# Gating one chunk later, the last logits and counts among batch 2's down products, table entries read once a tile, row maximum over three quarters and one

## The diff under test

FIRST goes from 4 to 5 and REST from 2 to 3: FFN step k stands one chunk later in the queues of VectorE, ScalarE and GpSimd. TensorE computes the last batch's logits ahead of batch 2's down products, its logit rows and the counts inside them. Around the first expert tile, ScalarE's down copies and tanh stand ahead of a chunk's exponentials, and VectorE's two products ahead of its scans. TensorE reads the entries of the expert table once a tile, one step ahead. In the last stage the row maximum is taken over 1,536 and 512 columns instead of twice 1,024, and the third gelu goes ahead of the rounding of the tile before.

```diff
-    FIRST = 4
+    FIRST = 5
-    REST = 2
+    REST = 3
...  ScalarE
-                if z == NCH + 3:
+                if k == NT - 5:
+                    logit_copy(B - 1)
+                if k == NT - 1:
                     act.wait_ge(s_scat, 16 * NT)
                     act.wait_ge(s_stat, NU)
                     xe_load(0)
...
+                if k == NT:
+                    down_copy(NT - 2)
+                    down_copy(NT - 1)
+                    gate_tanh(NT)
                 if 4 <= k < NT and c == 0:
                     down_copy(k - 2)
+                if k == NT - 4:
+                    down_copy(k - 1)
...
                 if 0 <= k < NT and c == 0:
-                    logit_copy(k // 4)
-                    if k == NT - 4:
-                        down_copy(k - 1)
+                    if k < NT - 4:
+                        logit_copy(k // 4)
                     gate_tanh(k)
...
-                if z == NCH + FIRST:
-                    down_copy(NT - 2)
-                    down_copy(NT - 1)
-                if z == NCH + 2:
+                if k == NT - 2:
                     act.wait_ge(s_sq, 1)
...
-            gate_tanh(NT)
...  ScalarE, last stage
                     gelu(t, 1)
+                if t < NT:
+                    gelu(t, 2)
                 if t >= 1:
                     scale_2(t - 1, 0)
                 if t + 2 < NT:
                     scaled_1(t + 2)
-                if t < NT:
-                    gelu(t, 2)
...  TensorE
+            def counts():
+                pe.wait_ge(s_wsum, 1)
+                mm(MPS[:, 384:386], ones[:], wsum[:], start=True, stop=True)
+                pe.wait_ge(s_oh, 1)
+                mm(MPS[:, 128:256], upper, rt[:, 5, :], start=True, stop=True)
+                mm(MPS[:, 256:384], ones[:], rt[:, 5, :], start=True, stop=True).then_inc(s_cum, 1)
...
-                if c == 0:
+                if c == 0 and b < B - 1:
                     logits(b)
-                if k == NT - 4:
-                    down(k - 1)
-                    logit_rows(b)
...
                 if c == 3 and b < B - 1:
-                    down(4 * b, 4 * b + 1)
                     if b < B - 2:
-                        down(4 * b + 2, 4 * b + 3)
+                        down(4 * b, 4 * b + 1)
                     else:
-                        down(4 * b + 2)
+                        pe.wait_ge(s_yq, 4 * B)
+                        logits(B - 1)
+                        down(4 * b, amid=lambda: logit_rows(B - 1))
+                        down(4 * b + 1, amid=counts)
+                    down(4 * b + 2, 4 * b + 3)
...
             pe.wait_ge(s_tab, 1)
+            e_entry(0)
+            e_entry(1)
             e_gate(0)
...
+                if s + 2 < NS:
+                    e_entry(s + 2)
                 e_down(s)
...  VectorE
-                if n is not None:
-                    scans(n)
                 if k == NT:
                     gate_t(NT)
                     hidden(NT)
+                if n is not None:
+                    scans(n)
                 if k == NT - 4:
                     logits(k // 4)
                     route_in()
+                    route_2(dve, st, v_)
                 if ks:
                     gate_t(ks[0])
-                if k == NT - 4:
-                    route_2(dve, st, v_)
...  VectorE, last stage
-                dve.wait_ge(s_gelu, 4 * t + 2 * h + 2)
-                st.mark(v_.tensor_reduce(S(a, 8 + h), gel[:, a, h * 1024:(h + 1) * 1024], AX.X, ALU.max,
+                dve.wait_ge(s_gelu, 4 * t + 3 + h)
+                st.mark(v_.tensor_reduce(S(a, 8 + h), gel[:, a, 3 * h * 512:(3 + h) * 512], AX.X, ALU.max,
```

More of the change, by code:

```diff
@@ L989, in e_in, with down @@
                 four(XPS, lambda q: xe[:, s % 2, q * P:(q + 1) * P], ident[:], s_xetr)
-            def down(*tiles):
+            def down(*tiles, amid=None):
                 for m in tiles:
@@ L1001, in down @@
                            start=j == 0, stop=False)
+                if amid:
+                    amid()
                 j = KF - 1
@@ L1087, in e_product, with e_entry @@
                 last.then_inc(done, 1)
[L1089 to L1093, removed]
+            entry = {}
+            def e_entry(s):
+                entry[s] = (pe.value_load(tabi[0:1, 1, s:s + 1], min_val=0, max_val=WE),
+                            pe.value_load(tabi[0:1, 0, s:s + 1], min_val=16, max_val=16 * E))
             def e_gate(s):
-                at = e_weights(s)
-                e_loaded(s, 0)
+                at, loaded = entry[s]
+                pe.wait_ge(s_wl[0], loaded)
                 pe.wait_ge(s_xeT, s + 1)
@@ L1102, in e_up @@
             def e_up(s):
-                at = e_weights(s)
-                e_loaded(s, 1)
+                at, loaded = entry[s]
+                pe.wait_ge(s_wl[1], loaded)
                 pe.wait_ge(s_h, NT + s)
@@ L1113, in e_down @@
             def e_down(s):
-                at = e_weights(s)
-                e_loaded(s, 2)
+                at, loaded = entry[s]
+                pe.wait_ge(s_wl[2], loaded)
                 pe.wait_ge(s_ehT, s + 1)
@@ L1356, in _ @@
                     quotient(n)
-                if z == NCH + 1:
+                if k == NT - 3:
                     dve.wait_ge(s_cum, 1)
```

## The computation

```python
# layer 0
y = wkv(r=x, k=f, v=f, w0, u0, cond)       # forward and backward scans along the tokens,
                                           # num / den, times sigmoid(x)
logits = y @ router_w                      # 8 experts, top 1
score = sigmoid(max(logits))
out = expert[argmax](y * score)            # silu(x Wg) * (x Wu) @ Wd
shared = silu(y @ sg) * (y @ su) @ sd
x = x + out + shared
# layer 1
r = wkv(r=x, k=f, v=f, w1, u1, cond)
h = gelu(bitlinear(r, w1))                 # ternary weights, rows rounded to 8 bits by
x = x + bitlinear(h, w2)                   # 127 / max(|row|)
```

## The kernel as it stood

| what | before |
|---|---|
| median of the runs | 649.6 us |
| the profiled execution's own time | 650.89 us |
| its span | 649.2 us |
| TensorE busy | 570.5 us (88%) |
| VectorE busy | 471.0 us (73%) |
| ScalarE busy | 344.4 us (53%) |
| GpSimd busy | 337.1 us (52%) |
| granted TensorE clock, 230 to 240 us | 0.66 (1.00 from 0 to 230) |
| reduction over 1,024 columns (L1408), mean of 32 | 1,212 ns |

### Its profile

How to read it: one execution, slowest core, us unless ns; L and a number is a source line. 1 busy time by engine, 2 the same in 40 slices (tenths; PEclk the granted TensorE clock), 3 DMA queues, 4 the chain that set the end, 5 groups by cost and what they waited for, 6 DMA issues and landing times.

```text
span 649.2 us, 7197 instructions
## 1 busy us (share of the span) xinstructions
PE 570.5 (88%) x1843; PEld 268.7 (41%) x1854; DVE 471.0 (73%) x604; ACT 344.4 (53%) x565; POOL 337.1 (52%) x330
## 2 busy tenths in 40 slices
PE   0008999999999978999999999999999877999996
PEld 0004444445445433444544545544444332444443
DVE  4897997997966666999998999401111078999983
ACT  5254745646532223656657523246551369899872
POOL 5886674865753735777767674601104843433200
PEclk9999999999999979899999999999999969999999
DMA  6546466364402732366667974976413954766753
GB/s 231 175 139 237 162 206 215 113 225 149 130 16 76 253 125 97 111 203 190 187 167 239 290 227 143 326 274 206 131 48 58 172 103 81 121 147 122 152 116 114
DMA packets 75734, 105.15 MB, mean 162 GB/s; under 512 B 43504, under 2 KB 43632, under 8 KB 72240
## 3 DMA queue, kind: packets, MB, share of 16 engines
q1 hardware_dynamic: 59440, 67.98, 34.4%
q0 software_dynamic: 9488, 24.39, 15.7%
q10 hardware_dynamic: 6768, 12.32, 5.5%
HBM read 72.43 MB, written 22.54 MB: 146 GB/s over the span
## 4 chain that ended last, share of the span: by engine, by line
PE 62%; DVE 11%; issue 10%; POOL 9%; ACT 4%; DMA 3%; POOLq 0%; ACTq 0%; DVEq 0%
PE bank L1085 20%; PE bank L1127 11%; PE bank L1197 7%; PE bank L1163 7%; PE bank L971 4%; PE bank L1065 4%; PE bank L1000 4%; DVE both L1251 3%; PE bank L1048 3%; POOL both L580 2%; DVE fwd L1230 2%; POOL both L585 2%; DVE fwd L1233 2%; POOL slot_rows L619 2%; DMA wexp<-in_expert_w_dram 1%
## 5 line engine op out<-in xcount | busy, mean ns | idle before, releaser
L1085 PE MATMUL bank<-wexp,work 128*128 x368 | 167.2, 598 | 2.8 <-issue 1.9
L1251 DVE RECIPROCAL both<-both 128x512 f32<-128x512 f32 x32 | 107.1, 3348 | 7.9 <-POOL both L580 7.9
L1085 PEld LDWEIGHTS bank<-wexp,work 128*128 128x128 f32 x368 | 68.8, 192 | 82.3 <-issue 82.3
L568 POOL TENSOR_TENSOR src<-src,kT 128x512 f32<-128x512 f32 x32 | 40.6, 1269 | 96.5 <-ACT src L706 87.5
L1127 PE MATMUL bank<-wexp,work 128*128 x184 | 82.7, 592 | 0.0
L1277 DVE SCALAR_TENSOR_TENSOR work<-work,bank 128x512 f32<-128x512 f32 x39 | 26.6, 681 | 75.0 <-ACT work L725 74.9
L1163 PE MATMUL bank<-region,wexp 128*128 128x512 bf16 x250 | 60.5, 391 | 5.5 <-ACT wexp L906 3.9
L1048 PE MATMUL bank<-region,wexp 128*128 128x512 f32 x128 | 59.6, 609 | 0.0
L1197 PE MATMUL bank<-region,wexp 128*128 128x512 bf16 x251 | 57.3, 379 | 1.8 <-DVE wexp L1432 1.6
L1065 PE MATMUL bank<-region,wexp 128*128 128x512 f32 x128 | 57.6, 592 | 0.0
L725 ACT ACTIVATE work<-bank 128x512 f32<-128x512 f32 x39 | 23.2, 594 | 64.6 <-PE bank L1085 37.2
(11 more groups left out here) (160 smaller groups left out, 1019.3 us busy)
## 6 DMA issues: line engine op xcount, KB each, us to landing
wexp<-in_expert_w_dram SPq DMA_DIRECT2D x24, 1024.0 KB, 7.1
slot_rows<-work SPq DMA_DIRECT2D x24, 256.0 KB, 3.8
work<-slot_rows ACTq DMA_DIRECT2D x23, 256.0 KB, 4.0
slot_out<-work ACTq DMA_DIRECT2D x23, 256.0 KB, 4.6
kT<-in_ft_dram SPq DMA_DIRECT2D x19, 256.0 KB, 2.6
tx<-in_xt_dram SPq DMA_DIRECT2D x16, 256.0 KB, 3.0
work<-in_w1t_dram SPq DMA_DIRECT2D x16, 256.0 KB, 3.2
work<-in_w2t_dram SPq DMA_DIRECT2D x16, 256.0 KB, 3.8
```

The source lines that it names most:

```text
L568: g.tensor_tensor(out=src[:, 1], in0=src[:, 0], in1=kT[:, n % 3], op=ALU.mult).then_inc(s_pre, 1)
L1085: last = mm(ps[:, :], xeT[:, s % 2, k, :], wexp[:, bass.ds(at + (m_ * KC + k) * F, F)], start=k == 0, stop=k == KC - 1)
L1251: v_.reciprocal(h_den, h_den).then_inc(s_rec, 1)
```

## A guess before measuring

The prediction took TensorE to bound the kernel where the change acts, through gated FFN and expert tiles. Its sum was 649.6 + 5 - 7 - 1.5 - 0.5 = 645.6 us, range 640.5 to 650.5.

## On the chip

New time over old: 1.0071, so slower.

The changed kernel takes 654.27 us, the median of 6 runs (653.43 to 656.63); its ratio to the kernel before is 1.0071, with a 95% interval of 1.005 to 1.0092. The prediction was 645.6 us, faster. The profiled execution took 654.14 us, its span is 652.4 us. TensorE is busy for 568.0 us (87%), VectorE for 471.3, ScalarE for 344.0, GpSimd for 339.8. TensorE is busy 2.5 us less than before in a span that is 3.2 us longer, so it is idle 5.7 us more: what is lost are waits, not work. (The profiled execution before was 650.89 us, above its median, so the two spans differ by less than the two medians.)

What follows compares the result with a forecast made beforehand.

Steps and rivals of the forecast that it cites:

- TensorE bounds the FFN: TensorE is busy almost without a gap from its first logits at 50.55 us to the gated FFN's end, then through the expert tiles.
- The size of the late start: At the FFN's start, ScalarE's logits copy moves to about 63.5 us, delaying the first up product 6.5 us; +5 after 1.5 slack.
- The last chunk at about 180 us: Before the expert tiles, VectorE delivers the last chunk at about 180 us, not 188.02; logits through scatter come 6 to 10 us earlier.
- the wait for the first expert tile: Between gated FFN and expert tiles, TensorE's 3.61 us wait goes, with some 3.4 us of half clock behind it: -7 us.
- The seam's new order: Between gated FFN and expert tiles, VectorE's expert products go ahead of scans, removing a 3.20 us wait; half counted: -1.5 us.
- Table entries: In the expert tiles, reading table entries earlier brings nothing, as TensorE is packed at 11.6 us a tile.
- Row maximum: In the last stage, the last reduction halves from 1.21 to an estimated 0.6 us, but rounding in between comes later: -0.5 us.
- The strongest way to the other side: Late start stays whole (+6.5 us); ScalarE, waiting for the first expert gate, starves VectorE: about 652 us; chance of slower 0.18.

## Review

### Why the prediction was wrong

The main cause: moving the FFN steps (the gating) one chunk later in the engines' queues makes TensorE start late. ScalarE's copy of batch 0's logits came behind the source of the next chunk in its queue, at 63.90 instead of 55.42 us, and TensorE waited 7.31 us for it. The first up product, which by the kernel's text needs nothing of that copy, stood behind the logit rows in TensorE's queue; no run moved it ahead of them. By the second gate product the lag was 10.5 us, and TensorE, with little slack behind, carried it to the end of the gated FFN. This is the term of the forecast that failed: counted at +5 us, it measured +9.5. With batch 0's first step alone put early in the queues, the kernel took 649.3 us instead of 654.3 (ratio to before 0.9996 instead of 1.0071), and the start of the last expert down product moved from 515.73 to 510.60 us.

- **That TensorE bounds the FFN, and that a late start would be carried through: right.** From the second gate product to the up product of step 11 the lag only fell from 10.5 to 9.5 us. I had allowed 1.5 us of slack.
- **The size of the late start, +6.5 us, of which +5 after slack: too small, and the largest miss of the sum.** The copy came when forecast (63.90; I had said 63.5). What I left out is that TensorE fell to 1.2 GHz after this wait: the granted clock was 0.50 from 64 to 68 us, the logit rows and the transposes took longer, and the up product took 5.79 us instead of 3.60. So the term counted at +5, after slack, measured +9.5 (10.5 less 1 of slack). I had counted the half clock at the seam as a gain and not at the start as a cost.
- **The last chunk at about 180 us, and positions and scatter 6 to 10 us earlier: wrong, and it follows from the first miss.** VectorE's queue ties chunk z to gating step z - 5, and TensorE's steps were 10 us late, so the chunk came no earlier: the last logits started at 187.95 us, before at 188.02. The late start had eaten most of the lead of one chunk (11.5 us, a quarter of the 46.1 us that a batch takes). The positions were ready at 201.10 instead of 202.58 us, 1.5 us earlier. But the last scatter waited 2.90 us for the last token tile, which TensorE's lag brings late: it was issued at 224.43 instead of 223.03, and the load of the first expert tiles at 231.55 instead of 230.14. With batch 0's first step alone put early, the last logits started at 182.40 us, the positions were ready at 195.55, 7.0 us earlier than before the change, and the load was issued at 225.99, 4.2 us earlier.
- **That the wait for the first expert tile (3.61 us) and its half clock go, -7 us: right in size, wrong in reason.** They went because TensorE arrived some 10 us later (240.4 us instead of 230.4), not because the tile came earlier. TensorE's lag fell from 10.2 to 3.5 us there. Of these 6.7 us, 3.7 are the wait, which can only hide lateness, and 3.0 the half clock behind it, which was saved. What the early logits did was to keep the tile from lagging: with them put back behind the down products, the chain lagged with TensorE, the wait (3.88 us) was back and the kernel took 659.0 us.
- **The seam's new order, -1.5 us: wrong in sign.** The wait of 3.20 us for the hidden tile went, but it had cost little: the first down product needs ScalarE's copy of the transposed hidden tile, which stands in its queue behind a chunk's exponentials, so TensorE now waits 6.61 us for that instead. And the copy itself came later. VectorE's scans now stand behind the expert tile's two products and start 1.3 us later after the first expert gate product than before (8.48 us instead of 7.18); GpSimd's sum and its guard (the operation that limits a chunk's exponents) and the exponentials follow, and the copy comes 1.6 us later (20.86 instead of 19.25). The half clock behind the longer wait adds 1.5 us (the down product takes 5.14 us instead of 3.60). With the old order put back alone the kernel took 652.1 us, about 2 us less.
- **Table entries, nothing:** a tile takes 11.6 us in both kernels, as forecast; no run has this edit by itself. **Row maximum, -0.5 us:** with it put back alone 654.0 us; no effect that can be told.
- **The strongest way to the other side** (the late start stays whole, ScalarE starves VectorE and takes the seam's gain back, 652 us) came near in its number and was right on the late start, not on its second step: ScalarE's exponentials started 6.28 us after the first expert gate product in both kernels, so nothing starved there, and it was VectorE's own order that delayed its scans.

With the measured sizes the sum comes out: 649.6 + 9.5 for the late start - 7 for the first expert tile + 2 for the seam's new order gives about 654 us.

The chain behind the seam's new order can be read in the changed kernel's timeline, VectorE, GpSimd and ScalarE, 255 to 272 us:

```profile
255.34 0.69 DVE L1289 SCALAR_TENSOR_TENSOR work<-work,bank 128x512 f32<-128x512 f32 x1
256.06 0.69 DVE L1306 SCALAR_TENSOR_TENSOR work<-work,bank 128x512 f32<-128x512 f32 x1
256.67 1.22 DVE L1242 TENSOR_TENSOR_SCAN fwd<-bank,src 128x512 f32<-128x512 f32 x1
...
261.72 1.63 POOL L585 TENSOR_TENSOR both<-both,kT 128x512 f32<-128x512 f32 x1 [1.29 <-DVE both L1253]
...
265.63 0.61 POOL L560 TENSOR_SCALAR ex<-kT 128x512 f32<-128x512 f32 x1
...
266.28 0.63 ACT L697 ACTIVATE ex<-ex 128x512 f32<-128x512 f32 x1 [7.58 <-POOL ex L560]
...
269.05 0.60 ACT L768 ACTIVATE work<-bank 128x512 f32<-128x512 f32 x1
```

The scan and the copy in the kernel before:

```profile
251.92 1.22 DVE L1230 TENSOR_TENSOR_SCAN fwd<-bank,src 128x512 f32<-128x512 f32 x1
...
263.99 0.60 ACT L768 ACTIVATE work<-bank 128x512 f32<-128x512 f32 x1
```

The copy that the down product needs (L768) is ready to run once its transposes at 258.92 us are done, but it stands behind exponentials that sat idle for 7.58 us until GpSimd's guard (L560) at 265.63. The kernel before has that guard at 260.89, and its first expert gate product 3.5 us earlier (244.74 instead of 248.19). By the Trainium skill (Perfetto Trace Analysis, "Tensor Engine Instruction (MATMUL, LD_WEIGHTS)") the execution queues of ScalarE, VectorE and GpSimd are strictly first in, first out; the trace agrees, with these rows.

### What to carry to other kernels

In a pipeline of in-order queues, a stage moved one step later costs up to a step at the start, once, before it can give any slack: look at which first instruction of the packed engine stands behind it, keep that first step early by itself, and look at the next step's wait as well. A wait that vanishes because its engine comes late only hides the lateness; it is a gain only if what it waited for came earlier, so compare the producer's start times, not the waits. And when a wait is priced, price the half clock behind it, on both sides of the sum.

### What the runs showed of the hardware that I had not expected

A wait of TensorE of only 2.08 us was followed by the lower clock. In the kernel with batch 0's first step early, the windows view shows it (granted clock third from the end of each row):

```profile
65.00:68.00 3.00, 0.92 (x3) 0.10 (x2) 2.93 (x5) 1.54 (x5) 2.92 (x4) 1.00 0.12 40
68.00:71.00 3.00, 3.00 (x8) 1.46 (x9) 2.96 (x3) 0.97 (x3) 2.78 (x3) 0.58 0.85 259
71.00:74.00 3.00, 3.00 (x8) 1.29 (x7) 2.93 (x4) 3.00 (x7) 1.11 (x1) 0.85 1.05 381
```

The product behind it took 5.30 us instead of 3.60: the half clock cost 1.7 us beside a wait of 2.08. At the first expert down product a wait of 6.46 us in that kernel and of 6.61 us in the changed one cost 2.85 and 1.54 us more in the products behind them (6.45 and 5.14 us instead of 3.60), so in these rows the cost does not go by the length of the wait.
